# Layer 1's finish with channels on partitions

### Which function is being tuned?

```python
def _L1(z):
    zn = _sparse_norm(z, alpha_in, beta_in)      # one mean and one variance
    a = sigmoid(_lin(zn, W_ga, b_ga)) * _lin(zn, W_la, b_la)
    b = sigmoid(_lin(zn, W_gb, b_gb)) * _lin(zn, W_lb, b_lb)
    k = einsum('bitc,bjtc->bijc', a, b)
    kn = _sparse_norm(k, alpha_o, beta_o)
    return sigmoid(_lin(zn, W_go, b_go)) * _lin(kn, W_lo, b_lo)

x = x + _L0(_gn(x))
x = x + _L1(_gn(x))                              # the output
```

### What does the change do?

Layer 1's product is now stored to a second scratch tensor by channel and row plane, with rows of 128 floats, four transfers for each pair of channels. Its product has rows i on partitions and the columns sorted by even and odd pixel, so the stationary operand is contiguous and the moving one has stride 2. The finish loads blocks of 16 rows with channels on partitions (two transfers of 64 partitions with 8 KB each). The scale of the normalization goes into the output weights, its shift and the biases into one number a partition. GpSimd adds the two halves of x1, and the sum is transposed back on TensorE at the end and evicted by ScalarE.

```diff
 # SyncE, store of a pair of channels
+                    else:
+                        for e in range(2):
+                            c = q * CHUNK + (2 * pair + e)
...
+                            for h in range(2):
+                                sp.dma_start(k_dram[:, ds(c, 1), h * P:(h + 1) * P, :].rearrange("q c m p -> m (q c) p"),
+                                             st1[:, pair % 2, e, h * ROWS:(h + 1) * ROWS].rearrange("m (q p) -> m q p", q=2)
+                                             ).then_inc(p_stored[pair % 2], 16)
 # SyncE, the finish
+                    def load_k(b):
+                        s = b % PS1
+                        for q in range(2):
+                            sp.dma_start(kt[q * CH:(q + 1) * CH, s, :],
+                                         k_dram[q, :, b * PR1:(b + 1) * PR1, :].rearrange("c r p -> c (r p)")
+                                         ).then_inc(kt_in[s], 16)
+                    for s in range(2):
+                        sp.wait_ge(p_stored[s], 16 * (CH // 4) * 5)
+                    sp.wait_ge(ein_done, 2 * CH)
+                    for b in range(PS1):
+                        load_k(b)
+                    for b in range(NB1):
+                        if b + PS1 < NB1:
+                            sp.wait_ge(z1_done, (b + 1) * PG1)
+                            load_k(b + PS1)
+                        sp.wait_ge(ob_ready, (b + 1) * PG1)
+                        sp.dma_start(out_tok[:, b * PR1:(b + 1) * PR1, :],
+                                     ob[:, b % PS1].rearrange("p (r m) -> p r m", m=ROW)
+                                     ).then_inc(ob_stored[b % PS1], 16)
 # TensorE, gate of a group
+                        bank, hi, lo = PS[:, g % 4, :], w_hi[:, E_G:E_Z], w_lo[:, E_G:E_Z]
+                        mm(bank, hi, half(g, 0), True, False)
+                        mm(bank, lo, half(g, 0), False, False)
+                        mm(bank, hi, half(g, 1), False, True).then_inc(gate1_done, 1)
 # TensorE, einsum stage
-                                last = mm(PS[:, 4 + c % 4, jq * ROWS:(jq + 1) * ROWS],
-                                          ab[:, kq, 2 * c + 1, jq::2], ab[:, kq, 2 * c, :], kq == 0, kq == 1)
+                                    last = mm(dst.rearrange("m (q p) -> m q p", q=2), a[:, h * P:(h + 1) * P],
+                                              b.rearrange("k (p q) -> k q p", q=2), kq == 0, kq == 1)
 # TensorE, the finish
+                    small([(PS[:, 7, 4:5], RAW[:, W_Z:W_N], T[:, 8:9])])
+                    for step in range(NG + 2):
+                        g = step
+                        if g < NG:
+                            if g % PG1 == 0:
+                                pe.wait_ge(kt_in[g // PG1 % PS1], 32 * (g // PG1 // PS1 + 1))
+                            reached(pe, y1_done, g - 1)
+                            mm(PS[:, 4 + g % 2, :], EFF[:, E_Z:E_N],
+                               kt[:, g // PG1 % PS1, g % PG1 * BANK:(g % PG1 + 1) * BANK]).then_inc(z1_done, 1)
+                        g = step + 2
+                        if AHEAD <= g < NG:
+                            pe.wait_ge(gate1_ready, g - 3)
+                            project_gate(g)
+                        g = step - 2
+                        if 0 <= g < NG:
+                            pe.wait_ge(o_done, g + 1)
+                            reached(pe, ob_ready, g - 1)
+                            for r in range(GR):
+                                last = nc.tensor.transpose(PS[:, 6 + g % 2, r * P:(r + 1) * P],
+                                                           x1sum[:, g % 4, r * P:(r + 1) * P], ident)
+                            last.then_inc(back_done, 1)
-                        mm(bank, ONES3[:, :], BROW[:, :].unsqueeze(1).to_broadcast([P, GR, ROW]), True, False)
-                        for r in range(GR):
-                            dst = PS[:, 2 + g % 2, r * P:(r + 1) * P]
-                            mm(dst, half(g, 0)[:, r * P:(r + 1) * P], unscale, True, False)
-                            last = mm(dst, half(g, 1)[:, r * P:(r + 1) * P], unscale, False, True)
 # ScalarE
+                            nc.scalar.activation(gate1[:, k % 4], PS[:, k % 4, :], ACT.Sigmoid,
+                                                 bias=T[:, 32:33], scale=T[:, 28:29]).then_inc(gate1_ready, 1)
...
+                        nc.scalar.activation(ob[:, s, k % PG1 * BANK:(k % PG1 + 1) * BANK], PS[:, 6 + k % 2, :],
+                                             ACT.Copy).then_inc(ob_ready, 1)
 # GpSimd
+                nc.gpsimd.tensor_tensor(x1sum[:, k % 4], half(g, 0), half(g, 1), ALU.add).then_inc(x1sum_done, 1)
 # VectorE
+                        V.scalar_tensor_tensor(gate1[:, k % 4], PS[:, 4 + k % 2, :], col(34), gate1[:, k % 4],
+                                               ALU.add, ALU.mult).then_inc(y1_done, 1)
...
+                        V.scalar_tensor_tensor(x1sum[:, k % 4], x1sum[:, k % 4], col(24), gate1[:, k % 4],
+                                               ALU.mult, ALU.add).then_inc(o_done, 1)
```

More of the change, by code:

```diff
@@ L52 @@
 AHEAD = 4
+PR1 = 16
+PG1 = PR1 // GR
+PS1 = 4
+NB1 = ROWS // PR1
 SPREAD_LAG = 5
@@ L93, in build @@
     p_dram = nc.dram_tensor("p_scratch", [P, CH // 2, 2 * ROWS * 2], f32, kind="Internal").ap()
+    k_dram = nc.dram_tensor("k_scratch", [2, CH, ROWS, P], f32, kind="Internal").ap()
     p_blocks = p_dram.rearrange("p c (q r e) -> p (c q) (r e)", q=2, e=2)
@@ L238, in build @@
         msk_done_v = sem("msk_done_v")
-        gate_bias_added = sem("gate_bias_added")
+        kt_in = [sem(f"kt_in{s}") for s in range(PS1)]
+        gate1_done = sem("gate1_done")
+        gate1_ready = sem("gate1_ready")
+        z1_done = sem("z1_done")
+        y1_done = sem("y1_done")
+        x1sum_done = sem("x1sum_done")
+        o_done = sem("o_done")
+        back_done = sem("back_done")
+        ob_ready = sem("ob_ready")
+        ob_stored = [sem(f"ob_stored{s}") for s in range(PS1)]
         prod_done = [sem(f"prod_done{layer}") for layer in range(2)]
@@ L367, in _ @@
                         store_pair(q, pair)
+                if layer == 1:
+                    for pair in range(CHUNK // 2):
+                        store_pair(NQ - 1, pair)
+                    def load_k(b):
[17 more added lines that the diff above has]
+                                     ).then_inc(ob_stored[b % PS1], 16)
+                    for s in range(PS1):
+                        sp.wait_ge(ob_stored[s], 16 * (NB1 // PS1))
+                    break
                 first_pieces = {0: (0, 16), 2: (16, 36), 4: (36, 56)}
@@ L396, in _ @@
                             slot = 2 * s + h
-                            row = sp.snap(b2 * (2 * BR) + (slot * HR + (HS * HR if layer == 0 else 0)))
+                            row = sp.snap(b2 * (2 * BR) + (slot * HR + HS * HR))
                             p_row = sp.snap(b2 * (2 * BR) + (s * BR + 2 * BR))
[L399 to L408, removed]
+                            groups = sp.snap(b2 * (2 * BG) + ((slot + 1) * HG))
+                            tiles = sp.snap(b2 * (2 * BG) + ((s + 1) * BG))
+                            sp.wait_ge(x1tr_done, groups)
+                            load_rows(row, slot)
                             if h == 0:
@@ L412, in _ @@
                                 load_p(p_row, s)
[L413 to L422, removed]
+                sp.wait_ge(xadd_done, NG)
+                sp.dma_start(brow1[0:2, :], bias1).then_inc(brow1_in, 16)
         @block.tensor
@@ L605, in chunk @@
                         reached(pe, free, q * CHUNK + (max(c - 3, 0) + CH * layer))
-                        for jq in range(2):
+                        for h in range(2):
+                            dst = PS[:, 4 + c % 4, h * ROWS:(h + 1) * ROWS]
                             for kq in range(2):
-                                last = mm(PS[:, 4 + c % 4, jq * ROWS:(jq + 1) * ROWS],
-                                          ab[:, kq, 2 * c + 1, jq::2], ab[:, kq, 2 * c, :], kq == 0, kq == 1)
+                                a, b = ab[:, kq, 2 * c, :], ab[:, kq, 2 * c + 1, :]
+                                if layer == 0:
+                                    last = mm(dst, b[:, h::2], a, kq == 0, kq == 1)
+                                else:
+                                    last = mm(dst.rearrange("m (q p) -> m q p", q=2), a[:, h * P:(h + 1) * P],
+                                              b.rearrange("k (p q) -> k q p", q=2), kq == 0, kq == 1)
                         last.then_inc(ein_done, 1)
@@ L642, in _ @@
                     small([(PS[:, 7, 2:3], ones, T[:, 3:4])])
-                w_out = EFF[:, E_Z:E_N] if layer == 0 else RAW[:, W_Z:W_N]
-                base = NG * layer
-                pe.wait_ge(free, CH * (layer + 1) if layer == 1 else CH)
+                    small([(PS[:, 7, 4:5], RAW[:, W_Z:W_N], T[:, 8:9])])
+                    pe.wait_ge(weights_ready, 2)
```

(147 more changed lines are left out.)

106 lines of the change are left out of this document (48 added, 58 removed).

### What does the profiler show before the change?

How to read it: one execution, slowest core, us unless ns; L and a number is a source line. 1 busy time by engine, 2 the same in 40 slices (tenths; PEclk the granted TensorE clock), 3 DMA queues, 4 the chain that set the end, 5 groups by cost and what they waited for, 6 DMA issues and landing times.

```text
span 1175.3 us, 38412 instructions
## 1 busy us (share of the span) xinstructions
PE 1060.9 (90%) x15477; PEld 899.3 (77%) x15482; DVE 847.4 (72%) x1436; ACT 643.1 (55%) x1005; POOL 330.2 (28%) x287
## 2 busy tenths in 40 slices
PE   4569888579999999979999977999999997999997
PEld 4433333258898988968999966888988886999997
DVE  5635988976876868679888887445354544899997
ACT  4546565355666656566776653545454444544443
POOL 0000634487190826417777740000000000000000
PEclk9989999869999999989999987999999999999999
DMA  9920000000303021299998600030211208989973
GB/s 271 289 67 9 0 1 0 1 2 3 145 4 125 22 91 57 74 236 243 199 207 193 144 1 3 4 144 5 108 40 62 85 21 220 182 186 200 203 180 109
DMA packets 242327, 121.50 MB, mean 103 GB/s; under 512 B 134788, under 2 KB 233476, under 8 KB 242184
## 3 DMA queue, kind: packets, MB, share of 16 engines
q1 hardware_dynamic: 242184, 119.34, 40.4%
HBM read 68.99 MB, written 50.33 MB: 102 GB/s over the span
## 4 chain that ended last, share of the span: by engine, by line
PE 78%; DVE 9%; issue 3%; SPq 3%; POOL 2%; DMA 2%; ACT 2%; DVEq 0%; POOLq 0%; another core or an unknown queue 0%; ACTq 0%
PE PS L428 71%; PE PS L656 5%; SPq L316 3%; PE PS L688 2%; DMA AB<-x 2%; DVE AB L1120 1%; POOL XT_ALL L883 1%; POOL AB L302 1%; DVE XT_ALL L1141 1%; DVE XT_ALL L1326 1%; DVE WK L1177 0%; DVE REC L1318 0%; PE PS L442 0%; DVE T L974 0%; DVE S L1225 0%
## 5 line engine op out<-in xcount | busy, mean ns | idle before, releaser
L428 PE MATMUL PS<-EFF,XT_ALL 64*128 64x64 f16 (+1 forms) x11136 | 396.4, 202 | 6.8 <-POOL XT_ALL L883 3.6
L428 PEld LDWEIGHTS PS<-EFF,XT_ALL 64*128 64x128 f16 (+1 forms) x11136 | 364.4, 97 | 41.6 <-issue 15.1
L428 PE MATMUL PS<-AB 128*128 128x256 f32 (+2 forms) x1221 | 313.9, 407 | 30.6 <-ACT AB L760 10.6
L428 PEld LDWEIGHTS PS<-AB 128*128 128x128 f32 (+2 forms) x1226 | 227.9, 188 | 113.5 <-ACT AB L760 28.8
L788 ACT ACTIVATE WK<-PS,T 128x512 f32<-128x512 f32 x256 | 175.4, 687 | 144.1 <-PE PS L428 132.5
L302 POOL TENSOR_TENSOR AB<-WK,MS 128x512 f32 x96 | 130.7, 1391 | 105.5 <-DVE WK L1177 105.3
L1182 DVE TENSOR_TENSOR AB<-PS,WK 128x512 f32 x128 | 87.4, 690 | 63.6 <-ACT WK L788 62.9
L883 POOL TENSOR_TENSOR XT_ALL<-AB,XT_ALL 128x512 f32 (+1 forms) x59 | 69.8, 1191 | 178.8 <-DVE XT_ALL L1141 168.6
L1177 DVE TENSOR_TENSOR WK<-PS,WK 128x512 f32<-128x512 f32 x128 | 86.8, 689 | 31.2 <-ACT WK L788 24.3
L1199 DVE BATCH_NORM_STATS2 REC<-WK 128x512 f32 x64 | 44.4, 694 | 76.9 <-ACT WK L809 76.9
L843 ACT ACTIVATE WK<-PS,T 128x512 f32<-128x512 f32 x64 | 49.7, 779 | 86.2 <-PE PS L656 86.2
(11 more groups left out here) (187 smaller groups left out, 1436.2 us busy)
## 6 DMA issues: line engine op xcount, KB each, us to landing
AB<-x SPq DMA_DIRECT2D x64, 512.0 KB, 7.0
p_scratch<-WK SPq DMA_DIRECT2D x64, 512.0 KB, 2.6
AB<-p_scratch SPq DMA_DIRECT2D x58, 512.0 KB, 7.3
out<-AB SPq DMA_DIRECT2D x16, 1024.0 KB, 5.6
AB<-p_scratch SPq DMA_DIRECT2D x4, 640.0 KB, 5.8
RAW<-w SPq DMA_DIRECT2D x2, 256.0 KB, 2.7
AB<-spread SPq DMA_DIRECT2D x1, 512.0 KB
AB<-p_scratch SPq DMA_DIRECT2D x2, 256.0 KB, 3.2
```

Of the source, the lines that this page charges most:

```text
L428: return nc.tensor.matmul(dst, lhsT, rhs, start=start, stop=stop)
```

### How long did it take before?

| | |
|---|---|
| median of 3 runs | 1178.67 us (1177.79 to 1178.84) |
| the profiled execution | 1177.06 us, span 1175.3 us |
| TensorE (PE) busy | 1060.9 us, 90% |
| VectorE (DVE) busy | 847.4 us, 72% |
| ScalarE (ACT) busy | 643.1 us, 55% |
| GpSimd (POOL) busy | 330.2 us, 28% |
| chain that ended last | PE 78%, DVE 9% |
| mean granted clock | 0.967 of full speed |
| one VectorE scalar_tensor_tensor of 128x512 f32 with one input in PSUM (L1293) | 0.745 us |
| one ScalarE activation of 128x512 f32 | 0.62 to 0.78 us |
| one GpSimd operation of 128x512 f32 (L883) | 1.19 us |
| 1,024 KB store to the output | 5.6 us to landing |

### Did it help?

Faster: a run takes 3.0% less time than it did.

The kernel now takes 1143.11 us (median of 4 runs, 1142.07 to 1143.80) against 1178.76 us before in the same session. The ratio is 0.9698, with a 95% interval of 0.9681 to 0.9714: 35.6 us faster. The forecast was 1142 us.

What follows compares the result with a forecast made beforehand. The prediction took TensorE to bound the finish, with DMA close: 2.0 us a group, 128 us in all, saves 42 us; 5 us are given back, so 1178.7 - 42 + 5 = 1142 us. Range 1128 to 1162 us.

Steps and rivals of the forecast that it cites:

- TensorE sets the pace of the finish, and a group falls from 2.66 to 1.95 us: Layer 1's finish: TensorE bounds each four-row group; dropping the bias matmul and x1's return takes it from 2.66 to 1.95 us.
- The width of the matmuls changes little (0.67 to 0.64 and 0.89 to 0.87): Finish, per group: 512-column matmuls take the gate from 0.67 to 0.64 us and the output from 0.89 to 0.87.
- The transfers come close, at 1.87 us a group, so I expect 2.0 us: Finish: 256 KB loaded and 256 KB stored per group at 281 GB/s need 1.87 us; group expected at 2.0 us.
- The einsum stage gives back 1 us, by its stores: Einsum stage: stores in 512-byte pieces, four transfers a pair of channels, were expected to add 1 us.
- strongest way to end slower: 512-byte stores stretch 32 channel pairs by 1 us each, finish stays near 2.6 us a group: about 1211 us; slower 0.08.
- The head of the finish is 2 us later: Start of the finish: first block loads only after the last store lands, statistics get another small matmul; about 2 us.
- The end is 2 us longer: End of the finish: transposing and evicting the result was expected to add another 2 us.

### Why the forecast came true, and which of its steps missed

The main cause of the outcome is work that left TensorE in the finish. In each of 64 groups the kernel before ran a bias matmul (0.21 us) and eight matmuls that brought x1 back to pixels on partitions (0.45 us). With channels on partitions the bias is one number a partition, applied by VectorE and ScalarE in operations that are there anyway, and GpSimd and the last VectorE operation add x1. With these nine matmuls put back into the new kernel it took 1183.97 us, 40.9 us more than the 1143.11 us of the change and 0.43% more than the kernel before. The gain also needed the lighter VectorE, though that brought nothing alone: VectorE was busy 2.44 us of the 2.66 us of an old group and is busy 1.50 us of a new one, so by this estimate the old VectorE work would have kept a group near 2.44 us. No run tried that.

Point by point:

- *TensorE sets the pace of the finish, and a group falls from 2.66 to 1.95 us.* Right: 1.94 us, made of 0.86 (0.87 forecast), 0.65 (0.64) and 0.43 (0.44). Reading starts of successive rows, and not their durations, is what made this exact: the records overlap, and by durations alone the old group would have been 3.5 us.
- *The width of the matmuls changes little (0.67 to 0.64 and 0.89 to 0.87).* Right. With 128-column matmuls in the new layout the kernel took 1145.98 us, 2.9 us more.
- *The transfers come close, at 1.87 us a group, so I expect 2.0 us.* The floor of 1.87 us was right, and what was put on top of TensorE's own 1.95 us for it was not. The group stayed at 1.94 us, and from the first matmul to the last operation the finish gained 45.0 us. The forecast had 42 for the groups less 2 for the longer end, so 40. Transfers and VectorE do stand close behind. With two of the three gate matmuls left out TensorE alone would need 1.51 us a group; it took 1.56 us, paced by VectorE, as long as the lead of the blocks loaded ahead lasted, and then 1.86 us, waiting for each block.
- *The einsum stage gives back 1 us, by its stores.* This step failed, in size and in cause. The stage gave back 5.2 us. The forecast's strongest way to end slower rested on the same stores (1 us more for each pair of channels, and a finish that stays near 2.6 us a group), and neither part happened. The cost came from the moving operand, which the new column order reads with a stride of 2 in two runs of 128: 512 records took 116.9 us instead of 111.4. Read without a stride, with the stores as they are, they took 111.3 us and the kernel 1136.81 us, 6.3 us less. The stride was named in the description of the change, and the forecast put no price on it.
- *The head of the finish is 2 us later.* Mis-sized: 4.5 us. Two things grew. The statistics take 3.6 us longer up to the end of their last operation (990.56 to 997.42 before, 6.9 us from the start of the last eviction; 995.74 to 1006.19 after, 10.5 us), of which 2.5 us are three small VectorE operations that ran while GpSimd was busy. But the first block of layer 1's product came later still: its load is issued 4.2 us after the last eviction began, since all stores have to land first, and the first matmul starts 7.8 us after that. With GpSimd held back the statistics ended 2.5 us earlier and the time was 1142.20 us, the same within the intervals. With the first block also loaded ahead of the others, 7.5 us passed all the same and the time was 1142.03 us. Neither of the two edits moved the start by more than 0.4 us; the load of the first 1 MB sets it.
- *The end is 2 us longer.* Near: the last output matmul starts 4.2 us before the last operation (1130.20 to 1134.43), where it was 2.6 us (1167.12 to 1169.70).

So the forecast of 1142 us is close to 1143.11 us in part because errors cancelled: the finish gained 5 us more than forecast, and the einsum stage and the head gave back 4.2 and 2.5 us more.

### What carries over to other kernels?

Where the matmuls of a stage run back to back, count what leaves TensorE and what it costs from start to start; a layout that turns a bias and a residual into per-partition numbers and additions on engines with room was worth 41 us here, and wider matmuls with four times fewer weight loads 3 us. Look at the next engine too: the work that left VectorE was what let the group follow TensorE down. A layout is paid for where it is produced: look at every access that the new order makes strided, the moving operands first. A prefetch that a new layout forbids puts the first load on the path; here it took 7.8 us from its issue and made the head 4.5 us longer, since the statistics ran beside it. And work started early on another engine can slow the small serial steps beside it.

### What did the runs show of the hardware?

- A stride of 2 floats in the moving operand made f32 matmuls of 256 columns 5% slower (116.9 against 111.3 us for 512 records). Before the change it was the stationary operand that had this stride, at 111.4 us: there it cost nothing that shows. The runs do not tell whether it is the stride or the break of the columns into two runs of 128. The Trainium skill, page "SBUF — State Buffer", section "Door 1: The DMA port swizzle", says that full bandwidth needs at least two accesses in each 16-byte line; a stride of 8 bytes has two, so by that it would be free, and here it was not quite.
- Small VectorE operations on 128x1 with two or more inputs in SBUF took 0.91 to 1.07 us while GpSimd ran its sums and 0.16 to 0.22 us with GpSimd held back. A tensor_scalar and a reciprocal in the same stretch stayed at 0.16. The Trainium skill, page "SBUF — State Buffer", section "Who interferes with whom", says that a VectorE instruction with two SBUF inputs contends with a GpSimd instruction that reads SBUF, and that the one which issues second is held until the first is through. The trace agrees: the three slow ones had two SBUF inputs, and two of them lasted about as long as one GpSimd sum (4.47 us for four). Which engine pays depends on how they fall together: with GpSimd held back at the head, GpSimd's sums in the groups that followed took 1.15 us instead of 1.31, and VectorE's 128x512 operation with two SBUF inputs 1.18 us instead of 0.75, at the same 1.94 us a group.
- The first 1 MB of layer 1's product, sent as two transfers to 64 partitions each, took 7.5 us from issue to the first matmul with nothing else loading, so about 140 GB/s with the latency in it. The Trainium skill, page "SBUF — State Buffer", section "Door 1: The DMA port swizzle", says that a transfer to partitions 0 to 63 reaches half of the ports that one to all 128 reaches. No run here loaded the block across all 128 partitions, so that part was not tried.
- At the head TensorE ran only a few small matmuls (1.6 us busy between 996 and 1007 us), and the granted clock was 0.50 (1.2 GHz) from 1000 to 1007 us. It was back at 0.98 from 1013 to 1015 us, after output matmuls without a pause from 1007.77 us on. The first three of them took 5.25 us (1007.77 to 1013.02), where three at full clock (2.4 GHz) take 2.6, so the pause cost some 2.6 us beyond its own length. The kernel before paid for its pause too, so not all of this is a loss against it: its clock was 0.50 from 998 to 1002 us, and four output matmuls took 1.70 us (1000.59 to 1002.29) instead of 0.89.
